# Combining the Strassen products of a pair-interaction kernel in PSUM, with a new order of the products, shared biases and field loads issued by ScalarE

## The edit

The order of TensorE's products in a Strassen turn is new, and the first one (P1) is no longer issued in the turn before. The sums that ScalarE copied out to `c12` and `c22`, with VectorE adding there, are now formed by VectorE from PSUM and the SBUF tile `p5` and written to PSUM banks; ScalarE's copies go from three to two for a Strassen pair. S4's rounding and subtraction are merged with those of A12 and A22, and prepared for the next pair in the turn before. ScalarE adds the bias of half of each plain pair, in a 1024-column instruction, and of the Strassen pair in two such ones instead of four of 512; GpSimd keeps one bias a turn. All results are stored from six `staged` tiles of 1024 columns. Plain turns of short rows alternate between `sums` and `parts`. The loads of fields, but for the first ones, are issued by ScalarE. The second fields of each block's first row are taken in the opposite order, and the buffers for preparing the next row's samples are filled in other turns.

```diff
--- before.py
+++ after.py
...
+STAGES = 6
 WARMERS = 20
...
-            turn.period = k - leads if s else None
+            turn.period = k - leads(row) if s else None
+            turn.tile = tile
+            tile += 4 if s else 2
...
+def lowers_next(turn, t):
+
+    if not periods(turn.row):
+        return rounds_next(turn)
+    if turn.row + 1 == BLOCKS * ROWS:
+        return False
+    if late_raw(turn.row + 1):
+        return turn.period == 4 + t
+    if periods(turn.row) == 2:
+        return turn.k == 1 + t
+    return turn.k == 2 + t
+
+
+def borrows(turn):
+
+    return not periods(turn.row) and turn.plain.n % 2 == 1
...
+            def store_plain(turn, m):
+                u, o = turn.plain, turn.tile + (2 if turn.strassen else 0) + m
+                sp.wait_ge(biased[m], u.n + 1)
                 sp.dma_start(out_cols[:, u.pair, m, block_cols(u.blk)], staged[:, o % STAGES]
                              ).then_inc(stored[o % STAGES], 16)
...
             def store_late(turn):
-                store_plain(turn.plain, 1)
+                store_plain(turn, 1)
                 u = turn.strassen
                 if u:
-                    sp.wait_ge(s_biased, 4 * u.n + 4)
-                    sp.dma_start(out_cols[:, u.pair, 0, block_tile(u.blk, 1)], c12[:, u.n % 2]
-                                 ).then_inc(c12_stored[u.n % 2], 16)
+                    for m in range(CHUNKS):
+                        o = turn.tile + m
+                        sp.wait_ge(s_biased, CHUNKS * u.n + m + 1)
+                        sp.dma_start(out_cols[:, u.pair, m, block_cols(u.blk)], staged[:, o % STAGES]
+                                     ).then_inc(stored[o % STAGES], 16)
 
...
                 u = turn.plain
+                own = not borrows(turn)
                 if m == 0 and t == 0:
                     pe.wait_ge(w_lo_ready, u.n + 1)
+                    if borrows(turn) and turn.before.strassen:
+                        pe.wait_ge(s_multiplied, 4 * (turn.before.strassen.n + 1))
                 if t == 0 and u.n > 0:
-                    pe.wait_ge(multiplied, CHUNKS * (u.n - 1) + m + 1)
...
+                    before = turn.before if borrows(turn.before) == borrows(turn) else turn.before.before
+                    if before:
+                        pe.wait_ge(multiplied, CHUNKS * before.plain.n + m + 1)
...
-                        mm = pe.matmul(sums[:, m, tile(t)], w_plain[:, u.n % 2, w, PLAIN_BLOCK[m][c]],
+                        mm = pe.matmul(sums[:, m, tile(t)] if own else parts[:, TILES * m + t],
+                                       w_plain[:, u.n % 2, w, PLAIN_BLOCK[m][c]],
                                        x_split[:, turn.row % 2, x, c, tile(t)],
                                        start=(c == 0 and w == HI and x == HI), stop=(c == CHUNKS - 1 and w == LO))
...
-                coming = turn.starts()
+                row, u, s = turn.row, turn.plain, turn.strassen
                 if s is None:
                     plain(turn, 0, 0)
                     plain(turn, 0, 1)
                     plain(turn, 1, 0)
-                    if coming:
-                        first_product(coming, row)
                     plain(turn, 1, 1)
                     continue
                 chain = R1 + s.n % 2
                 t_rows = TROWS.index(row)
-                plain(turn, 0, 0)
+                pe.wait_ge(a11_lo_ready, s.n + 1)
+                if turn.period == 0:
+                    pe.wait_ge(multiplied, CHUNKS * (u.n - turn.k))
+                if s.n > 0:
+                    pe.wait_ge(s_multiplied, 4 * (s.n - 1) + 2)
+                product(chain, A11, x_part(row, 0, 0), True, False, chain_done)
                 pe.wait_ge(s123_lo_ready, s.n + 1)
                 if turn.period == 0:
                     pe.wait_ge(t_lo_ready, 4 * t_rows + 1)
-                pe.wait_ge(copied, 3 * s.n + 1)
+                if s.n > 0:
+                    pe.wait_ge(s_multiplied, 4 * (s.n - 1) + 3)
+                product(C12_BANK, S1, t_part(T1), True, False, side_done)
+                plain(turn, 0, 0)
+                if turn.period == 0:
+                    pe.wait_ge(t_lo_ready, 4 * t_rows + 2)
+                pe.wait_ge(copied, 2 * s.n + 1)
                 product(chain, S2, t_part(T2), False, False, chain_done)
                 plain(turn, 1, 0)
-                if turn.period == 0:
-                    pe.wait_ge(t_lo_ready, 4 * t_rows + 2)
-                if s.n > 0:
-                    pe.wait_ge(c12_added, s.n)
-                product(P5_BANK, S1, t_part(T1), True, False, side_done)
-                if turn.period == 0:
-                    pe.wait_ge(t_lo_ready, 4 * t_rows + 3)
-                pe.wait_ge(copied, 3 * s.n + 2)
-                product(chain, S3, t_part(T3), False, False, chain_done)
-                plain(turn, 0, 1)
                 pe.wait_ge(a12_lo_ready, s.n + 1)
                 product(C11_BANK, A12, x_part(row, 1, 0), False, True, side_done)
                 if turn.period == 0:
+                    pe.wait_ge(t_lo_ready, 4 * t_rows + 3)
+                pe.wait_ge(c12_added, s.n + 1)
+                product(chain, S3, t_part(T3), False, False, chain_done)
+                plain(turn, 0, 1)
+                product(C12_BANK, S4, x_part(row, 1, 1), False, True, side_done)
+                if turn.period == 0:
                     pe.wait_ge(t_lo_ready, 4 * t_rows + 4)
-                pe.wait_ge(copied, 3 * s.n + 3)
+                pe.wait_ge(c22_added, s.n + 1)
                 product(chain, A22, t_part(T4), False, True, chain_done)
-                if coming:
-                    first_product(coming, row)
                 plain(turn, 1, 1)
-                pe.wait_ge(s4_lo_ready, s.n + 1)
-                pe.wait_ge(c22_added, s.n + 1)
-                product(P5_BANK, S4, x_part(row, 1, 1), False, True, side_done)
 
...
-                if n > 0:
-                    act.wait_ge(chain_done, 4 * n)
-                nc.scalar.copy(w_strassen[:, HI, A12:A22 + 1], ws_raw[:, n % 2, A12:A22 + 1]).then_inc(a12_hi_ready, 1)
-
...
+            def round_a12(n):
+
+                act.wait_ge(s_summed, 4 * (n + 1))
+                if n > 0:
+                    act.wait_ge(chain_done, 4 * n)
+                nc.scalar.copy(w_strassen[:, HI, A12:S4 + 1], ws_raw[:, n % 2, A12:A21 + 1]).then_inc(a12_hi_ready, 1)
 
...
-            def copy_u2(s):
-                act.wait_ge(chain_done, 4 * s.n + 2)
-                if s.n >= 2:
-                    act.wait_ge(c12_stored[s.n % 2], 16 * (s.n // 2))
...
-            def add_bias(s, part, m, tile_of):
-                act.wait_ge(s_multiplied, 4 * s.n + part)
-                column = CHUNKS * s.pair + m
-                nc.scalar.activation(tile_of, tile_of, ACTF.Identity, bias=biases[:, column:column + 1]
-                                     ).then_inc(s_biased, 1)
+            def copy_p5(s):
+                act.wait_ge(side_done, 3 * s.n + 1)
+                if s.n > 0:
+                    act.wait_ge(c22_added, s.n)
+                nc.scalar.copy(p5[:], parts[:, C12_BANK]).then_inc(copied, 1)
+
+            def add_bias(turn):
+                u, o = turn.plain, turn.tile + (2 if turn.strassen else 0)
+                act.wait_ge(multiplied, CHUNKS * u.n + 1)
+                nc.scalar.activation(staged[:, o % STAGES], staged[:, o % STAGES], ACTF.Identity,
+                                     bias=biases[:, CHUNKS * u.pair:CHUNKS * u.pair + 1]).then_inc(biased[0], 1)
+
...
+            def load_field(blk, f):
...
+                if blk == 1:
...
+                        act.wait_ge(s_multiplied, 4 * (n + 1))
...
+                             ).then_inc(slot_landed[slot_of(f)], 16)
+
...
+
+            def load_ahead(turn):
+
+                row = turn.row
+                if turn.first and 1 <= row % ROWS < ROWS - 3:
+                    load_field(row // ROWS, row_field(row + 2))
+                if turn.k == 1 and row_field(row) == 1:
+                    load_in_turn(row, 0)
+                if turn.k == 4 and row_field(row) == 0:
+                    load_in_turn(row, 1)
+
+                if row == ROWS - 1 and turn.k in RELOADED:
+                    load_field(1, RELOADED[turn.k])
...
-                coming = turn.starts()
                 if s is None:
                     if u.n > 0 and u.n + 1 < len(PLAIN):
                         round_weights(u.n + 1)
-                    if splits_next(turn):
+                    load_ahead(turn)
+                    if rounds_next(turn):
                         round_row(turn.row + 1, 0)
                         round_row(turn.row + 1, 1)
+                    if next_has_t(turn):
+                        round_t(turn.row + 1, T1)
+                        round_t(turn.row + 1, T2)
+                    add_bias(turn)
                     if turn is TURNS[PREPARE]:
                         round_a11(0)
                         round_s123(0)
```

(164 more changed lines are left out.)

147 lines of the change are left out of this document (37 added, 110 removed).

## The program it belongs to

```python
NUM_FIELDS, EMBED = 16, 256
row_idx, col_idx = np.triu_indices(NUM_FIELDS, k=1)
p = emb_inputs[:, row_idx]
q = emb_inputs[:, col_idx]
out = jnp.einsum('bpe,pef->bpf', p, weight) * q + bias
```

## Where the time went without the edit

| what | value |
|---|---|
| median of 3 runs | 1390.46 us (1389.9 to 1392.36) |
| the profiled execution | 1387.27 us |
| its span | 1385.5 us |
| TensorE matmul busy | 1286.4 us (93%), 5498 matmuls |
| TensorE weight load busy | 1029.4 us (74%) |
| VectorE busy | 1023.5 us (74%) |
| ScalarE busy | 693.0 us (50%) |
| GpSimd busy | 1072.5 us (77%) |
| mean granted TensorE clock | 0.994 |
| DMA queue of all transfers | 350.41 MB, 71.8% of 16 engines |

### One profiled run, no edit

The page is one execution under the profiler, slowest core; times in us unless marked ns, Lnnn a source line. Parts: engine busy times, 40 slices in busy tenths (PEclk is TensorE's granted clock), DMA queues, the critical chain, the costliest instruction groups (busy, mean ns, idle before and its releaser), DMA issues.

```text
span 1385.5 us, 17696 instructions
## 1 busy us (share of the span) xinstructions
PE 1286.4 (93%) x5498; PEld 1029.4 (74%) x5498; DVE 1023.5 (74%) x1093; ACT 693.0 (50%) x1329; POOL 1072.5 (77%) x1194
## 2 busy tenths in 40 slices
PE   8798899999999999999989889999999999999998
PEld 6677677777777787877767667777777787878786
DVE  4577878777777877686675878787786778677776
ACT  2244545545545554654631445455455455546554
POOL 4677878878878887887866778788778788878875
PEclk9999999999999999999999999999999999999999
DMA  7767777767776677768877677776786766776676
GB/s 269 262 227 247 253 256 243 263 242 252 256 277 231 227 251 248 283 246 325 290 262 247 214 245 258 250 261 233 258 275 248 251 239 229 261 258 251 241 282 236
DMA packets 140509, 351.54 MB, mean 254 GB/s; under 512 B 15104, under 2 KB 15232, under 8 KB 140416
## 3 DMA queue, kind: packets, MB, share of 16 engines
q1 hardware_dynamic: 140416, 350.41, 71.8%
HBM read 98.69 MB, written 251.66 MB: 253 GB/s over the span
## 4 chain that ended last, share of the span: by engine, by line
POOL 40%; PE 34%; DVE 10%; issue 10%; DMA 3%; ACT 2%; SPq 0%; DVEq 0%; POOLq 0%; ACTq 0%
PE sums L343 21%; PE parts L352 14%; POOL staged L600 13%; POOL w_plain L556 5%; POOL s_raw L563 4%; POOL s_raw L565 4%; DVE staged L665 4%; POOL w_strassen L581 3%; POOL w_strassen L576 3%; POOL w_strassen L592 3%; POOL s_raw L568 3%; POOL ws_raw L571 2%; DMA w_raw<-wt 1%; DMA ws_raw<-wt 1%; DVE t_raw L654 1%
## 5 line engine op out<-in xcount | busy, mean ns | idle before, releaser
L343 PE MATMUL sums<-x_split,w_plain 128*128 128x512 f32 x3504 | 873.7, 392 | 47.4 <-DVE staged L665 38.1
L343 PEld LDWEIGHTS sums<-x_split,w_plain 128*128 128x128 f32 x3504 | 658.0, 189 | 201.7 <-DVE staged L665 38.5
L600 POOL TENSOR_SCALAR staged<-staged,biases 128x1024 f32<-128x1024 f32 x292 | 390.8, 1339 | 235.5 <-DVE staged L665 231.8
L665 DVE TENSOR_TENSOR staged<-sums,fields 128x1024 f32<-128x1024 f32 x292 | 356.0, 1221 | 122.0 <-PE sums L343 82.0
L352 PE MATMUL parts<-t_split,w_strassen 128*128 128x512 f32 x1128 | 302.8, 390 | 0.6 <-ACT c L484 0.6
L495 ACT ACTIVATE c<-c,biases 128x512 f32<-128x512 f32 x376 | 254.5, 722 | 91.1 <-DVE c L717 49.6
L352 PE MATMUL parts<-x_split,w_strassen 128*128 128x512 f32 x846 | 245.3, 398 | 43.0 <-POOL w_strassen L581 41.2
L352 PEld LDWEIGHTS parts<-t_split,w_strassen 128*128 128x128 f32 x1128 | 211.6, 188 | 46.5 <-ACT c L484 1.0
L556 POOL TENSOR_TENSOR w_plain<-w_raw,w_plain 128x512 fp32r<-128x512 f32 x146 | 193.0, 1322 | 49.9 <-ACT w_plain L422 49.9
L352 PEld LDWEIGHTS parts<-x_split,w_strassen 128*128 128x128 f32 x846 | 154.0, 188 | 97.8 <-POOL w_strassen L581 68.7
L689 DVE TENSOR_TENSOR c<-parts,c 128x512 f32<-128x512 f32 x94 | 64.8, 689 | 153.7 <-ACT c L490 153.7
(11 more groups left out here) (26 smaller groups left out, 837.8 us busy)
## 6 DMA issues: line engine op xcount, KB each, us to landing
out<-staged SPq DMA_DIRECT2D x292, 512.0 KB, 4.3
out<-c SPq DMA_DIRECT2D x376, 256.0 KB, 3.6
w_raw<-wt SPq DMA_DIRECT2D x146, 256.0 KB, 4.0
fields<-xt SPq DMA_DIRECT2D x33, 1024.0 KB, 8.6
ws_raw<-wt SPq DMA_DIRECT2D x94, 256.0 KB, 2.8
fields<-xt SPq DMA_DIRECT2D x2, 512.0 KB, 5.9
biases<-bt SPq DMA_DIRECT2D x1, 120.0 KB, 11.4
```

The lines of the kernel that those rows point to most:

```text
L343: mm = pe.matmul(sums[:, m, tile(t)], w_plain[:, u.n % 2, w, PLAIN_BLOCK[m][c]], x_split[:, turn.row % 2, x, c, tile(t)], start=(c == 0 an ...
L600: nc.gpsimd.tensor_scalar(staged[:, o % STAGES], staged[:, o % STAGES], 1.0, biases[:, column:column + 1], ALU.mult, ALU.add).then_inc(bia ...
L665: nc.vector.tensor_tensor(staged[:, o % STAGES], sums[:, m], fields[:, slot_of(u.j), m], ALU.mult).then_inc(multiplied, 1)
```

## Expected

TensorE was taken to bound the kernel. 1390.5 - 38 - 25 - 12 + 6 gave about 1321 us; as leads nearly free of waits could reach 1300, the forecast was 1316 us, range 1290 to 1350.

## Measured

New time over old: 0.952, so faster.

The kernel after takes 1323.67 us (median of 4 runs, 1323.15 to 1325.27) against 1390.29 us of the kernel before in the same comparison: the ratio is 0.952, 95% interval 0.9503 to 0.9536. Its profiled execution has a span of 1322.0 us.

The account below looks back on a forecast made before the run.

Parts of the forecast that it names:

- TensorE bounds the kernel: Whole kernel: 5498 matmuls, their number kept by the change, take 1267 us of the 1385.5 us span.
- The pace of 230.5 ns: Full Strassen turns before the change: TensorE makes 832 matmuls in 191.81 busy us, 230.5 ns each.
- step 5: Small gaps inside TensorE's busy time, some 19 us in all: 12 us of them come back.
- step 2: TensorE's 41.2 us wait for GpSimd's low parts of A12 and A22: made a turn ahead, about 38 us goes.
- step 3: GpSimd loses one 1339 ns bias a turn, counted within the 38 us gained on the A12 and A22 wait.
- The 38.1 us for VectorE's multiply: Plain pair, lead turns and short rows: new T1/T2 order, alternating banks and a multiply from PSUM give 25 us back.
- New waits: 6 us: ScalarE's three wide biases a turn between copies, and later stores with six shared buffers, cost 6 us net.
- ScalarE standing in a load's wait: P1's copy delayed, late stores holding VectorE's tiles: 1 us more in each of 94 Strassen turns, about 1410 us; slower 0.11.

## Afterwards

### Why the prediction was right in sum, and which of its terms were not

The kernel fell from 1390.5 to 1323.7 us, where 1316 us with a range of 1290 to 1350 was forecast. The main cause of the outcome is that TensorE no longer waits for the low part of A12, which GpSimd made too late, and hardly for VectorE's multiply, which frees the banks of the plain pair. Preparing the weight blocks A12 and A22 one turn ahead took 47.6 us off the kernel before by itself, and letting ScalarE add half of the plain pairs' biases took 28.4 us off by itself; both together gave 78.0 us (1311.93 us). The rest of the change gains some 20 us in the short rows (those of up to four pairs), and loses more than that in the Strassen turns, some 25 us of it by where it issues the field loads.

1. **TensorE bounds the kernel, and the number of matmuls sets the floor.** Right. With half of each store left out, the twenty long rows other than those of field 0 took 980.4 us for matmuls that need 980.6 us at 227 ns. The pace of 230.5 ns in the forecast was a little slow, since it held small gaps.
2. **A12's low part, made in the turn that uses it: 38 us.** The mechanism was right, and with the 12 us of step 5 the size too. Taking this wait away alone gave 47.6 us: in its trace TensorE's idle time fell by 31.8 us, since 18.7 us of waits for GpSimd's plain weights came up behind the 41.2 us (6.2 us before), and its busy time by 12.4 us.
3. **Less GpSimd work, counted as a help to step 2.** This step missed. With one bias a turn moved to ScalarE and nothing else, the wait for A12 stayed at 39.6 us, and still the time fell by 28.4 us. In that trace a VectorE multiply with two SBUF inputs took 740 ns instead of 913, a sum for T4 736 instead of 1506, and TensorE's waits for the plain multiply were 14.2 us instead of 38.1. The forecast had read the price of a bias on GpSimd (1339 ns), but not what it did to VectorE beside it.
4. **The 38.1 us for VectorE's multiply: 25 us back, by another order of T1 and T2 and by alternating banks in the short rows.** These waits fell to 4.5 us, but not for these reasons in the main. The moved bias alone took 23.9 us of them, as step 3 says. The alternation gave nothing that can be measured: without it the kernel took 1325.71 us. The order of T1 and T2 was not tried by itself. The short rows gained 21.9 us, and 20.6 of it only with the rest of the change, as they still took 136.8 us with the two parts above and 116.2 in the kernel after. The likely reason is the later place of the next row's rounding and remainder. In one such turn ScalarE had waited 5.54 us for a field to land, VectorE stood behind it, and TensorE lost 5.35 us to a multiply that was itself in time. This is read from the traces; the orders of rounding and of loading were not tried apart.
5. **Gaps inside the busy time: 12 us.** Right in size: busy time fell from 1286.4 to 1275.8 us, by 10.6 us.
6. **New waits: 6 us.** This term was mis-sized. Late stores with six shared buffers are what the forecast named, and VectorE's plain multiply does wait 107.5 us for them, against 26.4 us before; TensorE has 20.7 us of new waits for VectorE's multiply of C12, which stands behind it. In the Strassen turns behind the first of each row, TensorE takes 39.6 us more than its matmuls need, where it took 4.1 us more with the two parts alone: 35.5 us. More than half of that depends on the field loads, as the excess is 19.9 us with the loads held back. ScalarE starts a 1 MB load 1.8 us ahead of the late stores. In row 14, the last long row of the first block, which reloads four fields for the second block besides field 1, stores land after 6.3 us at the median instead of 4.5 (with SyncE's loads behind them). Holding the load behind the stores on the same queue gave 1297.13 us; SyncE issuing it behind them gave 1300.88 us; SyncE issuing it ahead of them gave 1332.21 us. So the place counts and not the queue. The forecast had the danger as ScalarE standing in a load's wait; the trace has no such wait, and the transfer went out too soon.

That the total came out within 8 us of the forecast is luck. The forecast had gains of 75 us, and the two parts alone gave 78.0 us, a third of it by a road that it didn't name. What it left out on both sides then nearly cancelled: some 20 us more in the short rows against a cost of 35.5 us in the Strassen turns, where 6 us was charged.

Open is how the remaining excess of rows 4-13 and 19-28 (the long rows of both blocks but the last; about 17 us with SyncE's loads) could be removed: with the stores halved it was gone, and more buffers were not tried. Open too is what the new order of the products and the sums in PSUM are worth: with the loads held back the kernel took 1297.13 us, some 15 us less than with the two parts alone, but its short rows alone are 19.1 us shorter, so in the long rows nothing of their worth is seen.

### What to carry to other kernels

Price an instruction of GpSimd also by what VectorE does beside it: look at the durations of VectorE's instructions with two SBUF inputs, not only at who waits for whom. When a tile's store gates the compute, issue large prefetches behind that store, on any queue, and check in the timeline when the transfer really goes out. A wait booked on an instruction that is itself short should be followed back along that engine's order, as it may be a load two engines away.

### What the runs showed of the hardware

- **A transfer issued by ScalarE overtakes ScalarE's own computing.** Written behind two biases and a rounding, it was issued 0.31 us before the first of them began and 2.6 us before the rounding. A wait for a semaphore of later work held it back (to 601.02 us in a turn whose stores went out at 598.22 us). So the order of the program, in which ScalarE's computing goes on, was not the order in which its transfer went out.
- **A load on the second queue nearly stopped the first for two microseconds.** This is the timeline of row 14 in the kernel after:

```profile
606.24 0.38 ACTq L472 DMA_DIRECT2D fields<-xt  x1
606.56 0.78 SPq L253 DMA_DIRECT2D ws_raw<-wt  x1
...
608.08 0.34 SPq L261 DMA_DIRECT2D out<-staged  x1
608.46 1.66 SPq L271 DMA_DIRECT2D out<-staged  x2
```

  By the packets of the trace, SyncE's queue moved 8 KB in the microsecond from 610 us and nothing in that from 611 us, though weights and, behind them, three stores of 512 KB had been issued, while ScalarE's queue moved 212 and 274 KB. The first piece of these stores moved at 613 us, 4.9 us after the issue; once they had the engines alone, from 615 us, they moved 419 KB in one microsecond. The Trainium skill (DMA: Bandwidth & Descriptors, "Issuing engines are not separate DMA queues") says that transfers of all issuing engines run on the same 16 engines and interleave. That they share them agrees with this trace. They interleaved from 609 us (98 KB of SyncE's queue, 147 of ScalarE's) and from 613 us (292 and 90 KB), and hardly in between. Why SyncE's queue stood still wasn't measured.
- **TensorE's clock fell with these stalls.** Row 14 had a mean granted clock of 0.93 in the kernel after. The clock stood at 0.50, the level of 1.2 GHz, in three stretches there, 13.7 us in all, each begun during or just after a stall; as an estimate, half of that time, 6.8 us, is what they cost of the row's 20.5 us above its need. It did not fall in each stall at once: after 2.82 us of idle time three matmuls took 0.95 us at 605.24 us and 1.62 us at 620.15 us. The whole run with SyncE's load ahead of the stores had 0.988, and the one with the load held back 0.997.
